# A transformer layer with 32 experts: all tokens routed first, expert rows gathered per token beside the attention

## The diff under test

- All four batches are routed while the first batch's attention runs; ScalarE takes over the normalising of rows (`normalise`) and the residual's start. The attention of batches 1 to 3 comes after the tiles.
- The plan is made for half batches: tiles are ordered by the half after whose scatters they are full (a "level"), and SyncE waits with the rows of a tile for the scatters that fill it (`dispatched`). The plan has 36 steps instead of 15.
- Rows scattered are now the 128 values alone, straight from the normalised rows `tt`.
- Tiles run in pairs. All `w2` and `b1` are loaded once; `w1` is loaded per tile. SyncE issues, for each pair, two row loads, two weight loads and one store of the pair's unweighted results to `ys` (`keep`).
- Each token's four result rows are gathered from `ys` by GpSimd: 128 indirect DMAs of 128 rows, from the time the tiles through level 7 are stored, with the last tokens' gathers behind the rest; a ring holds 16 token tiles. VectorE weighs and adds them (`sums`), after each batch's attention.
- `ys` is cleared once near the start. SyncE stores the output.

```diff
+            sp.wait_ge(planned, 1)
             pad_reg = [sp.alloc_register(f"pad_reg{n}") for n in range(PADS)]
             with sp.Fori(0, E // PADS) as t:
                 sp.reg_load(pad_reg, pad_at[0:1, bass.ds(t * PADS, PADS)])
                 for r in pad_reg:
                     sp.dma_start(slots[bass.ds(sp.snap(r, min_val=0, max_val=DUMMY - P), P), :], pad_rows[:])\
                       .then_inc(padded, 16)
+            sp.wait_ge(planned, PLAN_ROWS)
+            sp.dma_start(plan_dram.rearrange("(q p) c -> p q c", p=P), plan[:]).then_inc(plan_out, 16)
             sp.wait_ge(plan_out, 16)
             sp.dma_start(plan_row[:], plan_dram.rearrange("(a n) c -> a (n c)", a=1)).then_inc(plan_back, 16)
             sp.wait_ge(plan_back, 16)
...
+            def load_weights(u, r):
+                sp.dma_start(wx[:, u, :], w1[bass.ds(sp.snap(r, min_val=0, max_val=E - 1), 1), :, :]
+                             .rearrange("a p n -> (a p) n")).then_inc(weights_in[u // 2], 16)
+
+            def keep(it, q):
+                sp.dma_start(ys_v[:, bass.ds(it * U + 2 * q, 2), :], ye[:, 2 * q:2 * q + 2, :]).then_inc(kept[q], 16)
...
+            def load_rows(pair, r0, r1, need):
+                sp.reg_alu(half_reg, need, 1, ALU.max)
+                sp.wait_ge(dispatched, half_reg)
+                for u, r in ((2 * pair, r0), (2 * pair + 1, r1)):
+                    sp.dma_start(xg[:, u, :], slots[bass.ds(sp.snap(r, min_val=0, max_val=DUMMY), P), :])\
+                      .then_inc(rows_in[pair], 16)
...
+            for q in range(NP):
+                load_weights(2 * q, expert_reg[2 * q])
+                load_weights(2 * q + 1, expert_reg[2 * q + 1])
+                if q < ROWS_AHEAD:
+                    load_rows(q, row_reg[2 * q], row_reg[2 * q + 1], need_reg[q])
+            sp.wait_ge(cleared, 16 * 4)
+
+            def step(it, q, weights, rows):
+                sp.wait_ge(y_done, it * NP + q + 1 + HS)
+                keep(it, q)
+                if rows:
+                    load_rows((q + ROWS_AHEAD) % NP, row_reg[2 * q], row_reg[2 * q + 1], need_reg[q])
+                if weights:
+                    load_weights(2 * q, expert_reg[2 * q])
+                    load_weights(2 * q + 1, expert_reg[2 * q + 1])
+
+            def landed(it, q):
+                sp.wait_ge(kept[q], 16 * it + 16)
+                sp.sem_inc(tiles_done, 2)
+
+            with sp.Fori(0, LOOPS - 1) as it:
...
+                for q in range(NP):
+                    step(it, q, True, True)
+                    if q >= SEEN_LAG:
+                        landed(it, q - SEEN_LAG)
+                for q in range(NP - SEEN_LAG, NP):
+                    landed(it, q)
...
             # GpSimd
+            for h in range(HALVES):
+                b, g = h // 2, h % 2
+                pool.wait_ge(tt_done, BT * b + 4 * g + 4)
+                pool.wait_ge(route, ROUTE * b + POS_AT[g])
+                for m in range(HALF):
+                    if m == 4 and h > 0:
+                        dispatch(h - 1)
+                    n = SPREAD * b + HALF * g + m
+                    pool.indirect_dma_start(slots, bass.IndirectOffsetOnAxis(pos[:, n:n + 1], 0),
+                                            tt[:, n // K, :], None).then_inc(scattered[h], 16)
...
+            for t in range(TILES):
+                if t % BT == 0:
+                    pool.wait_ge(placed, t // BT + 1)
+                if t == 0:
+                    pool.wait_ge(planned, PLAN_NEEDED)
+                    pool.wait_ge(tiles_done, pool.value_load(needed[0:1, 0:1], min_val=U, max_val=U + SLOT_TILES))
+                if t == TILES - BT // 2:
+                    pool.wait_ge(tiles_done, pool.value_load(needed[0:1, 1:2], min_val=U, max_val=U + SLOT_TILES))
+                if t >= RING // K:
+                    pool.wait_ge(summed, t - RING // K + 1)
+                for n in range(K * t, K * t + K):
+                    pool.indirect_dma_start(fetched_row(n), None, ys, bass.IndirectOffsetOnAxis(back[:, n:n + 1], 0))\
+                        .then_inc(fetched[t], 16)
...
             # VectorE, after the tiles
+            row_max(1, 0)
+            row_max(1, 1)
+            attend(1, 2)
+            for t in range(0, BT, 2):
+                sums(t, 2)
+            attend(2, 3)
+            for t in range(BT, 2 * BT, 2):
+                sums(t, 2)
+            attend(3, None)
+            for t in range(2 * BT, TILES):
+                sums(t, 1)
```

More of the change, by code:

```diff
@@ L52, with transposed_at, layer @@
 EPS = 1e-5
[L53 to L59, removed]
+U = 16
+NP = U // 2
+PAIRS = SLOT_TILES // 2
+LOOPS = SLOT_TILES // U
+ROWS_AHEAD = 6
+HS = 8
+SEEN_LAG = 4
+RING = 64
+PLAN_COLS = 3
 PADS = 8
-PLAN = 15
+ROUTE = 10
+INDEX, HOT, PAIRED, MEMBER = 1, 2, 3, 4
+MASKED_AT, RANK_AT, POS_AT = [5, 8], [6, 9], [7, 10]
+PLAN_ROWS, PLAN_NEEDED, PLAN = 23, 24, 36
 PT_AT = [0, 2, 4, 6, 8, 9, 10, 11, 12]
[L65 to L68, removed]
+def transposed_at(r):
+    return 0 if r == 0 else 2 + 4 * (r - 1)
+def layer(nc, x, wqkv, bq, bk, bv, wo, bo, norm_scale, gate_wT, gate_b, w1, w2, b1, b2, out):
+    slots = nc.dram_tensor("slots", [DUMMY + P, D], F32).ap()
+    ys = nc.dram_tensor("ys", [SLOT_TILES * P, D], F32).ap()
+    plan_dram = nc.dram_tensor("plan", [2 * P, PLAN_COLS], I32).ap()
     ctx = ExitStack()
@@ L113, in layer @@
         nbits = sb("nbits", [P, 2, TILES], I32)
-        st_b = sb("st_b", [P, 3, BT])
         xn = sb("xn", [P, BT, D])
-        tt = sb("tt", [P, BT, D])
-        rs_b = sb("rs_b", [P, BT])
-        xnT = sb("xnT", [P, SEQ])
+        xnT = sb("xnT", [P, BATCHES, SEQ])
+        tt = sb("tt", [P, TILES, D])
+        lg = sb("lg", [P, TILES, E])
+        mx = sb("mx", [P, TILES, 8])
+        mi = sb("mi", [P, BT, 8], U32)
+        idxf = sb("idxf", [P, SPREAD])
+        onehot = sb("onehot", [P, BATCHES * SPREAD, E], BF16)
+        both = sb("both", [P, BT, 2, E], BF16)
+        member = sb("member", [P, TILES, E], BF16)
+        cw = sb("cw", [P, SPREAD, E])
+        rank = sb("rank", [P, SPREAD])
+        rank_e = sb("rank_e", [P, TILES, E])
+        pos = sb("pos", [P, BATCHES * SPREAD], U32)
+        dlt = sb("dlt", [P, TILES, K])
+        esum = sb("esum", [P, TILES])
+        erec = sb("erec", [P, TILES])
+        wk = sb("wk", [P, TILES, K])
+        comb = sb("comb", [P, TILES, E + 1])
+        spare = sb("spare", [P, SEQ])
+        combT = spare[0:E + 1, :]
+        ge = spare[:, 0:2 * BLOCKS].rearrange("p (q n) -> p q n", q=2)
+        pad_at = sb("pad_at", [P, E], I32)
+        upto_i = sb("upto_i", [P, HALVES, E], I32)
+        upto_s = sb("upto_s", [P, HALVES, E], I32)
+        full = sb("full", [P, LEVELS + 1, E])
+        fresh = sb("fresh", [P, LEVELS, E])
+        one_row = sb("one_row", [P, BLOCKS])
+        through = sb("through", [P, LEVELS, E])
+        offset = sb("offset", [P, LEVELS, E])
+        later = sb("later", [P, LEVELS, E])
+        hollow = sb("hollow", [P, LEVELS, E], I32)
+        start_row = sb("start_row", [P, BLOCKS + 1])
+        row_step = sb("row_step", [P, BLOCKS])
+        block_f = sb("block_f", [P, 2])
+        block_i = sb("block_i", [P, 2], I32)
+        row_f = sb("row_f", [P, 2])
+        plan = sb("plan_s", [P, 2, PLAN_COLS], I32)
+        plan_row = sb("plan_row", [1, 2 * PLAN_COLS * P], I32)
+        level_i = sb("level_i", [P, 2], I32)
+        needed = sb("needed", [1, 2], I32)
+        full128 = sb("full128", [P, HALVES, E])
+        back = sb("back", [P, BATCHES * SPREAD], U32)
+        held = sb("held", [P, BT, E])
+        back_f = sb("back_f", [P, SPREAD])
         qT = sb("qT", [P, SEQ])
@@ L219, in layer @@
         y_ps, y_done = sem("y_ps"), sem("y_done")
[L220 to L224, removed]
+        kept = [sem(f"kept{q}") for q in range(NP)]
+        tiles_done = sem("tiles_done")
+        fetched = [sem(f"fetched{t}") for t in range(TILES)]
+        summing, summed = sem("summing"), sem("summed")
+        stored = sem("stored")
+        NCONST, NTABLES = 10, 2
@@ new lines, in _ @@
+            at, end = PLAN_COLS * (U * (LOOPS - 1) + 2 * ROWS_AHEAD), PLAN_COLS * SLOT_TILES
+            sp.reg_load(row_reg[0:2 * (NP - ROWS_AHEAD)], plan_row[0:1, at + 1:end:PLAN_COLS])
+            sp.reg_load(need_reg[0:NP - ROWS_AHEAD], plan_row[0:1, at + PLAN_COLS + 2:end:2 * PLAN_COLS])
+            for q in range(NP):
+                step(LOOPS - 1, q, False, q + ROWS_AHEAD < NP)
+                if q >= SEEN_LAG:
+                    landed(LOOPS - 1, q - SEEN_LAG)
+            for q in range(NP - SEEN_LAG, NP):
+                landed(LOOPS - 1, q)
@@ L320, in _ @@
+            out_v = out.rearrange("(i p) d -> p i d", p=P)
+            for q in range(TILES // 4):
+                sp.wait_ge(summed, 4 * q + 4)
+                sp.dma_start(out_v[:, 4 * q:4 * q + 4, :], xs[:, 4 * q:4 * q + 4, :]).then_inc(stored, 16)
+            sp.wait_ge(stored, 16 * (TILES // 4))
         @block.gpsimd
```

(295 more changed lines are left out.)

911 lines of the change are left out of this document (355 added, 556 removed).

## What the kernel has to compute

```python
def _L0_attn_ref(x, wq, bq, wk, bk, wv, bv, wo, bo):
    Q = x @ wq + bq
    K = x @ wk + bk
    V = x @ wv + bv
    scores = jnp.einsum('bqk,bsk->bqs', Q, K) / scale
    mask = col <= row + 1
    scores = jnp.where(mask, -1000000000.0, scores)
    attn = jax.nn.softmax(scores, axis=-1)
    return jnp.einsum('bqs,bsk->bqk', attn, V) @ wo + bo

def _L0_ffn_ref(x, norm_scale, gate_w, gate_b, w1, b1, w2, b2):
    t = _rmsnorm(x, norm_scale)
    g = t @ gate_w.T + gate_b
    vals, idx = jax.lax.top_k(gf, K)          # K = 4 of E = 32
    w = jax.nn.softmax(vals, axis=-1)
    combine = jnp.zeros((T, E)).at[jnp.arange(T)[:, None], idx].add(w)
    h = _swiglu(jnp.einsum('th,efh->tef', tf, w1) + b1)
    hw = h * combine[:, :, None]
    return x + jnp.einsum('tef,ehf->th', hw, w2) + combine @ b2

xn = _layernorm(x)
x = x + _L0_attn_ref(xn, ...) + _L0_ffn_ref(xn, ...)
```

## Baseline

| | |
|---|---|
| median of 3 runs | 460.64 us (460.44 to 461.38) |
| the profiled execution | 460.15 us, its span 458.1 us |
| busy: PE, DVE, ACT, POOL | 323.2, 287.1, 230.3, 287.9 us |
| chain that ended last | POOL 26%, issue 19%, PE 17%, DMA 14%, DVE 12% |
| HBM read, written | 53.07 MB, 23.30 MB |

### Its profile

The page is one execution under the profiler, slowest core; times in us unless marked ns, Lnnn a source line. Parts: engine busy times, 40 slices in busy tenths (PEclk is TensorE's granted clock), DMA queues, the critical chain, the costliest instruction groups (busy, mean ns, idle before and its releaser), DMA issues.

```text
span 458.1 us, 10160 instructions
## 1 busy us (share of the span) xinstructions
PE 323.2 (71%) x2093; PEld 265.2 (58%) x2093; DVE 287.1 (63%) x1161; ACT 230.3 (50%) x716; POOL 287.9 (63%) x312
## 2 busy tenths in 40 slices
PE   3876989986998798048769597686869868990000
PEld 2445866873786487037667486675758757770000
DVE  6996775581678534127558577474767647880596
ACT  1563746653585453027547476474747647780000
POOL 3047777777777774716767777676776677777000
PEclk9897999999999999559889989898998889995555
DMA  6101111111111494937987878788787978830896
GB/s 181 30 29 50 53 53 47 52 52 52 54 54 53 85 152 93 295 98 191 280 250 225 241 208 258 198 258 231 207 258 209 267 222 240 256 110 0 289 393 235
DMA packets 74410, 74.58 MB, mean 163 GB/s; under 512 B 12458, under 2 KB 66136, under 8 KB 74388
## 3 DMA queue, kind: packets, MB, share of 16 engines
q1 hardware_dynamic: 47716, 49.23, 38.3%
q0 software_dynamic: 9216, 16.94, 11.0%
q10 hardware_dynamic: 17456, 8.16, 6.7%
HBM read 53.07 MB, written 23.30 MB: 167 GB/s over the span
## 4 chain that ended last, share of the span: by engine, by line
POOL 26%; issue 19%; PE 17%; DMA 14%; DVE 12%; ACTq 7%; ACT 4%; POOLq 1%; SPq 0%; DVEq 0%
POOL slots L370 24%; DMA parts<-ye,xg 11%; PE mid L599 6%; PE big L591 5%; PE big L592 4%; ACTq L790 4%; DVE ya L1179 2%; ACT xgT L763 2%; ACTq L798 2%; PE big L584 2%; POOL parts L377 2%; DVE yb L1181 2%; DVE xs L1184 2%; ACT ye L774 1%; DVE bnst L838 1%
## 5 line engine op out<-in xcount | busy, mean ns | idle before, releaser
L377 POOL DMA_INDIRECT parts<-ye,xg x160 | 157.0, 982 | 69.8 <-issue 36.0
L370 POOL DMA_INDIRECT slots<-pay,pos x128 | 127.1, 993 | 64.6 <-issue 42.4
L591 PE MATMUL big<-xgT,wx 128*128 128x128 f32 x320 | 75.1, 319 | 39.1 <-ACT xgT L763 38.2
L774 ACT ACTIVATE ye<-mid,xg 128x128 f32<-128x128 f32 x160 | 58.8, 368 | 78.9 <-PE mid L599 39.5
L591 PEld LDWEIGHTS big<-xgT,wx 128*128 128x128 f32 x320 | 53.1, 208 | 48.8 <-issue 26.8
L599 PE MATMUL mid<-wx,hw 128*128 128x128 f32 x320 | 75.2, 319 | 1.4 <-DVE hw L1145 0.8
L763 ACT ACTIVATE xgT<-big,bias_s 128x128 f32<-128x128 f32 x160 | 57.8, 361 | 20.1 <-PE big L584 20.1
L592 PE MATMUL big<-xgT,wx 128*128 128x128 f32 x320 | 67.0, 294 | 0.0
L1145 DVE SCALAR_TENSOR_TENSOR hw<-hl,sl 128x128 f32<-128x128 f32 x160 | 45.6, 285 | 32.8 <-ACT sl L769 31.3
L599 PEld LDWEIGHTS mid<-wx,hw 128*128 128x128 f32 x320 | 52.1, 204 | 15.0 <-DVE hw L1145 9.0
L584 PE MATMUL big<-ident,xg 128*128 128x128 f32 x160 | 46.9, 293 | 16.0 <-DMA xg<-slots 16.0
(11 more groups left out here) (153 smaller groups left out, 417.0 us busy)
## 6 DMA issues: line engine op xcount, KB each, us to landing
wx<-experts SPq DMA_DIRECT2D x160, 193.0 KB
yl<-parts SPq DMA_DIRECT2D x16, 512.0 KB, 10.9
xg<-slots ACTq DMA_DIRECT2D x91, 65.0 KB
xg<-slots SPq DMA_DIRECT2D x69, 65.0 KB
parts<-ye,xg POOLq DMA_INDIRECT x160, 3.4
slots<-pad_rows SPq DMA_DIRECT2D x33, 65.0 KB
xs<-x SPq DMA_DIRECT2D x4, 512.0 KB, 4.9
slots<-pay,pos POOLq DMA_INDIRECT x128
```

What stands on the lines that cost most here:

```text
L370: pool.indirect_dma_start(slots, bass.IndirectOffsetOnAxis(pos[:, n:n + 1], 0), pay[:, n, :], None, bounds_check=slot_limit, oob_is_err=Fa ...
L377: pool.indirect_dma_start(parts, bass.IndirectOffsetOnAxis(xg[:, u, DEST:DEST + 1].bitcast(U32), 0), ye[:, u, :], None, bounds_check=part_ ...
L591: pe.matmul(big[:, u % 2, 512:512 + P], wx[:, u, 0:D], xgT[:, u % 2, :], start=True, stop=True)
L774: act.activation(ye[:, u, :], mid[:, u % 2, 0:D], ACT.Copy, scale=xg[:, u, WEIGHT:WEIGHT + 1])\
```

## On the chip

Run time went up by 44.2%.

The changed kernel takes 664.82 us (median of 4 runs, 663.6 to 668.54) against 461.01 us of the kernel before beside it (460.44 to 462.88): a ratio of 1.4424, 95% interval 1.4351 to 1.4498. It is slower by 204 us.

What follows compares the result with a forecast made beforehand. SyncE's issues, then GpSimd's gathers, were to bound the kernel: tiles from 118 us, 198 us of issues to 316 us, 164 us of gathers, 5 us last sum and store, 2 us span: 487 us; predicted 486, range 450 to 508 us.

Steps and rivals of the forecast that it cites:

- Direction and size: Whole kernel: predicted 486 us, 450 to 508 us; chances slower 0.75, faster 0.22, same 0.03.
- The pace of SyncE: Tile stage: SyncE's five issues per two tiles, 0.53 to 0.56 us each, allow no pair under 2.65 us.
- the tiles as a plain row of issues: Tile stage: the first gather stands behind some 373 SyncE issues, 198 us, so it starts at 316 us.
- The start of the tiles: Before the tiles: routing and counts 90 us, 32 pad writes 20.8 us, plan read 6 us or more; tiles from 118 us.
- What sets the end: After the first gather: 128 GpSimd gathers at 1.28 us, 164 us, with attention, done near 450 us, hidden under them.
- The strongest other side: Tile stage: faster SyncE issues, tiles at 1.1 us ending at 294 us, kernel about 435 us; chance of faster 0.22.

## Review

### Why the prediction was wrong

The main cause of the 204 us: the tile stage grew from 217 to 357 us, 109 us of it at the ends of the nine repeated loops of eight pairs (35.9 us a loop instead of eight steps of 2.85 us), where SyncE, which issues every transfer of the tiles, first waits for a pair that TensorE's and VectorE's register loads hold up (4.05 and 3.78 us) and then issues nothing for 9.5 us, 8.18 us of them while it loads 40 values of the plan into its own registers. With the plan laid out so that these loads read neighbours, the kernel took 618.96 us; with VectorE's load also brought to a multiple of 16 bytes, 598.27 us, and the stage 285 us: 72 of the stage's 140 us, shown by taking them away, nearly all of it at the loop ends, where 41 of the 109 us are left. SyncE's three loads, now 3.6 us together, are up to 32 us of these 41 us in nine loops; how the rest of the stage's loss divides is not shown. The 69 us outside the tiles are another matter, read from the traces below.

- **Direction and size.** Slower was forecast, and rightly, but for the pace of the issues and the row of gathers; most of the loss came from what the sum did not have, so the right direction is in part luck. The forecast of 486 us, at most 508, was far too low. Against the sum's 487 us the profiled execution (668.54 us) is 182 us over: 22 us before the tiles, 143 us from the start of the tiles to the first gather, 17 us behind it.
- **The pace of SyncE.** It was said that five issues for a pair of tiles, 0.53 us each, can't take less than 2.65 us, though TensorE and DMA would allow 2.2 us. Within a loop the stores stand 2.85 us apart: right. With neighbouring, aligned loads and the weights of the later tiles not loaded, the stage fell from 285 to 253 us, 9 us of that because one register load fell away with them (0.97 us, nine times). The 2.2 us were not reached even so: away from the loop's end the stores of one loop then stood 1.8 to 3.0 us apart, 2.5 us on average.
- **The step that failed: the tiles as a plain row of issues.** The sum put 198 us of issues (373 at 0.53 us) between the start of the tiles and the first gather. It took 480.79 - 139.97 = 341 us, 143 us more, most of it the 109 us at the loop ends. The register loads between loops had no term in the sum. In the trace of the kernel before SyncE's are small, 1.25 us for 20 neighbours; the diff changed their stride, since it interleaves three columns and each load now takes one of them. What a stride costs stood in that trace too: ScalarE's load of 13 values at every second place took 2.96 us. In the trace after, 16 values at every third place take 3.26 us, 0.20 us each; 16 neighbours take 0.97 us, 0.06 us each. The Trainium skill, in the page Runtime: NRT & Kernel Launch, section Instruction fetch mechanics, puts a register load at about 200 ns per register even in bulk; it speaks of loads from HBM, and these read SBUF. The strided loads here agree with 3263 / 16 = 204 ns, the neighbouring ones do not with 974 / 16 = 61 ns, and there the measurement decides.
- **The start of the tiles.** 118 us were forecast, 140 us measured. The routing with its counts was put at 90 us, and the first pad was issued at 107.38 us; the pads took 19.39 us, 20.8 us being forecast; from the plan's read at 129.57 us it was 10.4 us to the first weight load, of which the register loads that open the stage are 7.7 us.
- **What sets the end.** It was said that 164 us of gathers would set it, with the attention hidden under them. Most gathers cost what was forecast, 1.25 to 1.29 us, but they ran beside the attention and are not in the chain. A piece of the chain's last part, in order of time (start us, us, what), shows what was there instead:

```profile
562.66 0.87 issue
563.53 8.03 DVE xs L1225 x31
...
571.66 0.35 DVE xs L1225
572.01 0.88 DVE neg_m L1082
```

  VectorE weighs and adds eight token tiles (line 1225) for 8.5 us between two attentions, and the next attention's first row maximum (line 1082) can only follow. This stands twice in the chain; 13 us of preparations by VectorE precede the three attentions (497 to 510 us), and another 23 us of the same sums end the kernel. So after the tiles come 13 + 128 + 29 = 170 us, where the kernel before had 42 us. As a number this step was off by little, and that is partly luck: from the first gather to the end 171 us were forecast and 188 us measured, and the last gather starts at 656.33 us, 5 us before VectorE's last sum (661.1 us). So the gathers, though not in the chain, ran nearly as late as it.
- **What the reordering gave, and took.** Outside the tiles 241 us became 310 us, by the windows of the two traces. One attention with all the routing (108 us) and three attentions with two sums between them (128 us) take 51 us more than the four attentions with routing before (185 us). Routing beside the attention was cheap there, about 40 us a batch with it and 30 us without; now the sums and a new start of the attention come in. Pads, plan and registers take 32 us where 14 us went by before the tiles; VectorE's preparations are 13 us; the sums and stores at the end are 13 us shorter (29 instead of 42 us). 51 + 18 + 13 - 13 = 69 us. In the five runs that shortened the tile stage, by up to 104 us, this part stayed at 311 to 317 us: that it stands by itself is shown, its division is read from the traces only.
- **The strongest other side.** It was that SyncE might issue faster and the kernel end near 435 us. Its five issues took 2.85 us a pair, 0.57 us each; this was never close.

### What to carry to other kernels

When a loop reads its plan into registers, count every register load of every engine in it as time in which that engine issues nothing, and lay the plan out so that a load reads neighbours from an aligned start. An engine that issues all transfers needs its own sum, holes at the loop's end included: here the pairs loaded ahead did not cover them, and TensorE waited 138.6 us for rows. And moving work that ran in the gaps of another stage pays only if the time that it leaves is shorter by more than what its new place costs.

### What the runs showed of the hardware that was not expected

- A register load of 16 values from SBUF: 3.26 us at every third place on SyncE (4.05 us on TensorE's queue, 3.78 us on VectorE's), 0.97 us for neighbours (1.11 us on TensorE's). Eight values take 1.66 us at every second place as at every sixth, about 0.2 us each again.
- Neighbours alone are not enough: VectorE's load of 16 took 3.82 us from an address 8 bytes past a multiple of 16 and 1.11 us from a multiple of 16. No other offset was tried.
- The plan of 3 KB took 2.6 us to land in HBM in pieces of 12 bytes and 11.4 us in pieces of 4 bytes.
